# Rope tables by packet from DRAM, weight splits two steps earlier, the residual loaded at the start

### What does this kernel compute?

```python
pos = cache_seqlens[:, None] + jnp.arange(seqlen)[None, :]
q = _rope(_rmsnorm(jnp.einsum('bsd,ed->bse', x, Wq).reshape(bsz, seqlen, HQ, D), q_norm_w), pos)
k = _rope(_rmsnorm(jnp.einsum('bsd,ed->bse', x, Wk).reshape(bsz, seqlen, HK, D), k_norm_w), pos)
v = jnp.einsum('bsd,ed->bse', x, Wv).reshape(bsz, seqlen, HK, D)
k_all = jnp.repeat(jnp.concatenate([k_cache[block_table].reshape(bsz, L, HK, D), k], axis=1), rep, axis=2)
v_all = jnp.repeat(jnp.concatenate([v_cache[block_table].reshape(bsz, L, HK, D), v], axis=1), rep, axis=2)
scores = jnp.einsum('bqhd,bkhd->bhqk', q, k_all) * SCALE   # cache keys past cache_seqlens masked
o = jnp.einsum('bhqk,bkhd->bqhd', jax.nn.softmax(scores, axis=-1), v_all)
x = jnp.einsum('bse,de->bsd', o.reshape(bsz, seqlen, HQ * D), Wo)   # then seven more layers, residual x
```

### What does the change do?

The rope tables are built in `y` (and x is first loaded into `xs`), stored to DRAM and read back as one packet of 256 KB for each step into a new two-slot tile `tab`; VectorE fills its first two slots by copies. The first two x packets are stored, and pieces 8 and 9 loaded, ahead of the masks. The residual load stands behind the stores of x, ahead of the cycles. `AHEAD` is 10, and the first split falls into cycle -2 where it fell into cycle 0. ScalarE's wait for the mask store is gone.

```diff
-AHEAD = 8
+AHEAD = 10
+    tab_scr = nc.dram_tensor("tab_scr", (NB, P, 4 * P), F32, kind="Internal").ap()
+    tab = sb("tab", [P, 2, 4, P])
-    x_raw = y[:, :]
+    x_raw = xs[:, :]
-    tables = xs[:, :].rearrange("p (b f n) -> p b f n", b=NB, f=4)
+    tables = y[:, :].rearrange("p (b f n) -> p b f n", b=NB, f=4)
-    def is_split(n):
-        return NB <= n < STEPS
@@ sync
+        def packet_tab(t):
+            sp.dma_start(tab[:, t % 2, :, :], tab_scr[t % NB]).then_inc(tab_land[t % 2], 16)
         sp.wait_ge(mask_done, 2)
         sp.dma_start(mask_scr, sq[0:NB, :, :].rearrange("p a b -> p (a b)")).then_inc(scr_mask, 16)
+        sp.wait_ge(tab_done, 4)
+        sp.dma_start(tab_scr.rearrange("b p n -> p b n"), tables.rearrange("p b f n -> p b (f n)")).then_inc(scr_tab, 16)
+        for b in range(2):
+            sp.dma_start(x_scr[b].rearrange("p (a n) -> p a n", a=2), x_split(b).bitcast(F32)).then_inc(scr_x[b], 16)
+        piece(NB)
+        piece(NB + 1)
         sp.wait_ge(scr_mask, 16)
         for t in range(2):
             packet_mask(t)
-        sp.wait_ge(tab_done, 4)
-        piece(NB)
-        piece(NB + 1)
         for b in range(2, NB):
             sp.wait_ge(x_lo, b + 1)
             sp.dma_start(x_scr[b].rearrange("p (a n) -> p a n", a=2), x_split(b).bitcast(F32)).then_inc(scr_x[b], 16)
-        for b in range(2):
-            sp.dma_start(x_scr[b].rearrange("p (a n) -> p a n", a=2), x_split(b).bitcast(F32)).then_inc(scr_x[b], 16)
+        sp.dma_start(xs[:, :], io["x"]).then_inc(res_in, 16)
         for c in CYCLES:
+            if is_step(c + 1) and is_step(c + 3):
+                sp.wait_ge(dve_rq, c + 2)
+                if c < 0:
+                    sp.wait_ge(scr_tab, 16)
+                packet_tab(c + 3)
-            if is_split(c + AHEAD) and is_split(c + AHEAD + 2):
+            if is_step(c + AHEAD + 2):
                 sp.wait_ge(act_w, split_of(c + AHEAD))
                 sp.wait_ge(dve_w, split_of(c + AHEAD))
                 piece(c + AHEAD + 2)
...
-        sp.wait_ge(dve_rq, STEPS)
-        sp.dma_start(xs[:, :], io["x"]).then_inc(res_in, 16)
         sp.wait_ge(res_in, 16)
@@ scalar
-        act.wait_ge(scr_mask, 16)
...
-            if is_split(c + AHEAD):
+            if is_step(c + AHEAD):
                 act.wait_ge(w_land[c % 2], landed(c + AHEAD) - landed(NB) + 16)
@@ vector
+        for b in range(2):
+            link(dve.tensor_copy(tab[:, b, :, :], tables[:, b, :, :]))
         def rope(t, heads, first, n, src):
             def table(i, lo_, hi_):
-                return tables[:, t % NB, i:i + 1, lo_:hi_].to_broadcast([P, n, hi_ - lo_])
+                return tab[:, t % 2, i:i + 1, lo_:hi_].to_broadcast([P, n, hi_ - lo_])
...
             if turn:
+                if c >= 1:
+                    dve.wait_ge(tab_land[(c + 1) % 2], landed(c - 1))
...
                 if c - 2 < NB:
+                    dve.wait_ge(scr_tab, 16)
                     dve.tensor_copy(cols, ps[:, PS_O:PS_O + D_MODEL]).then_inc(dve_y, 1)
...
-            if is_split(c + AHEAD):
+            if is_step(c + AHEAD):
                 dve.wait_ge(act_w, split_of(c + AHEAD))
                 lo(piece_cols(c + AHEAD, 1), w_raw[:, c % 2, :], piece_cols(c + AHEAD, 0), dve_w)
```

More of the change, by code:

```diff
@@ L120, in attention @@
     tok = sb("tok", [P, 2])
-    page_in, len_in, norm_in, scr_mask = (sem(n) for n in ("page_in", "len_in", "norm_in", "scr_mask"))
+    page_in, len_in, norm_in, scr_tab, scr_mask = (sem(n) for n in ("page_in", "len_in", "norm_in", "scr_tab", "scr_mask"))
     x_in, scr_x, first_w = ([sem(f"{name}{i}") for i in range(NB)] for name in ("x_in", "scr_x", "first_w"))
     res_in = sem("res_in")
-    x_land, mask_land, w_land = pair("x_land"), pair("mask_land"), pair("w_land")
+    x_land, tab_land, mask_land, w_land = pair("x_land"), pair("tab_land"), pair("mask_land"), pair("w_land")
     k_land, v_land = pair("k_land"), pair("v_land")
```

### What did one profiled run look like?

The page is one execution under the profiler, slowest core; times in us unless marked ns, Lnnn a source line. Parts: engine busy times, 40 slices in busy tenths (PEclk is TensorE's granted clock), DMA queues, the critical chain, the costliest instruction groups (busy, mean ns, idle before and its releaser), DMA issues. The chain is left out here.

```text
span 1909.3 us, 27244 instructions
## 1 busy us (share of the span) xinstructions
PE 1785.1 (93%) x9657; PEld 1533.4 (80%) x9657; DVE 1249.8 (65%) x2488; ACT 887.4 (46%) x2200; POOL 851.1 (45%) x835
## 2 busy tenths in 40 slices
PE   3999999999999999999999987996999967998998
PEld 3888888888888888888888865884888845877876
DVE  8788888888888888888888865644433335322322
ACT  4566666666666666666666543523101013322321
POOL 6777777777777777777776713200000002000000
PEclk9999999999999999999999987998699978997997
DMA  7333333333332333333332214412211031210210
GB/s 249 118 96 102 102 100 105 91 106 98 104 105 92 106 97 105 96 101 104 99 92 83 68 52 181 176 45 88 89 44 44 0 138 40 77 49 17 82 55 22
DMA packets 58485, 172.67 MB, mean 90 GB/s; under 512 B 14160, under 2 KB 14800, under 8 KB 54272
## 3 DMA queue, kind: packets, MB, share of 16 engines
q1 hardware_dynamic: 40608, 126.15, 19.3%
q0 software_dynamic: 17760, 45.02, 8.3%
HBM read 164.80 MB, written 6.31 MB: 90 GB/s over the span
## 5 line engine op out<-in xcount | busy, mean ns | idle before, releaser
L451 ACT ACTIVATE att_pt<-att_ps 128x512 fp32r<-128x512 f32 x320 | 191.3, 598 | 307.1 <-PE att_ps L342 307.0
L326 PE MATMUL att_ps<-att_w,att_x_pk 128*128 128x512 f32 (+1 forms) x1536 | 303.8, 348 | 28.4 <-DVE att_w L553 20.0
L553 DVE TENSOR_TENSOR att_pt<-att_ps,att_pt 128x512 fp32r<-128x512 f32 x320 | 220.8, 690 | 132.8 <-ACT att_pt L451 132.6
L288 POOL DMA_INDIRECT att_v_raw<-in_v_cache,att_idx_all x256 | 265.7, 1038 | 77.9 <-issue 77.3
L335 PE MATMUL att_ps<-att_kt,att_qt 128*128 128x320 f32 x1536 | 286.8, 322 | 3.5 <-DVE att_qt L553 3.0
L326 PEld LDWEIGHTS att_ps<-att_w,att_x_pk 128*128 128x128 f32 x1536 | 239.1, 192 | 56.7 <-issue 22.6
L288 POOL DMA_INDIRECT att_k_raw<-in_k_cache,att_idx_all x256 | 251.4, 982 | 71.8 <-issue 68.8
L348 PE MATMUL att_ps<-att_pt,att_v 128*128 128x512 f32 x960 | 279.8, 400 | 3.5 <-DVE att_pt L553 3.5
L335 PEld LDWEIGHTS att_ps<-att_kt,att_qt 128*128 128x128 f32 x1536 | 226.4, 189 | 3.9 <-DVE att_qt L553 3.2
L493 ACT ACTIVATE att_prob<-att_prob,att_low 128x640 f32<-128x640 f32 x256 | 211.2, 825 | 21.7 <-DVE att_low L636 21.7
L636 DVE CUSTOM_DVE_ANT_0 att_prob<-att_ps,att_mask 128x640 f32<-128x640 f32 x256 | 208.3, 814 | 0.5 <-PE att_ps L335 0.5
(11 more groups left out here) (295 smaller groups left out, 2651.4 us busy)
## 6 DMA issues: line engine op xcount, KB each, us to landing
att_x_pk<-x_scr SPq DMA_DIRECT2D x62, 512.0 KB, 3.8
att_mask<-mask_scr SPq DMA_DIRECT2D x64, 320.0 KB, 3.6
att_w_raw<-in_w_all SPq DMA_DIRECT2D x56, 320.0 KB, 3.0
y<-in_w SPq DMA_DIRECT2D x20, 768.0 KB, 4.3
mid_m_raw<-in_mask SPq DMA_DIRECT2D x8, 1024.0 KB, 5.0
moe_e_raw<-in_w_exp SPq DMA_DIRECT2D x8, 1024.0 KB, 4.8
att_k_raw<-in_k_cache,att_idx_all POOLq DMA_INDIRECT x256
att_v_raw<-in_v_cache,att_idx_all POOLq DMA_INDIRECT x256, 2.8
```

Source lines behind the costliest of these rows:

```text
L288: pool.indirect_dma_start(out=raw[:, t % 2, k, :], out_offset=None, in_=rows, in_offset=bass.IndirectOffsetOnAxis(ap=idx_all[:, t, k:k + 1 ...
L326: mm = pe.matmul(ps[:, out:out + n], x_pk[:, t % 2, a, k, :], weights(t, b, col + k * n, n), start=(i == 0 and k == 0), stop=(i == 2 and k ...
L451: act.activation(out, src, ACT.Copy).then_inc(done, 1)
L553: dve.tensor_tensor(out, src, high.bitcast(F32), ALU.subtract).then_inc(done, 1)
```

### How fast was the old version?

| | |
|---|---|
| median of 3 runs | 1912.32 us (1911.08 to 1913.56) |
| profiled execution | 1911.08 us, span 1909.3 us |
| TensorE matmul busy | 1785.1 us, 93% |
| VectorE, ScalarE, GpSimd busy | 65%, 46%, 45% |
| DMA | 172.67 MB, mean 90 GB/s |
| attention stage | 0 to 1155 us of the span |

### What was predicted before the run?

The prediction took TensorE to bound the steady stretch and the startup, through its DMA queue, to set the change: +17 + 0 + 0 gives 1929 us, range 1920 to 1938, with 0.92 for slower.

### What happened to the run time?

Slower: a run takes 0.96% more time than it did.

The changed kernel took 1930.73 us (median of 4 runs, 1926.47 to 1932.99) against 1911.70 us for the kernel before in the same comparison: a ratio of 1.0096, 95% interval 1.0077 to 1.0115. It is slower by about 18 us. The profiled execution took 1929.61 us, its span is 1927.8 us.

The account below looks back on a forecast made before the run.

Parts of the forecast that it names:

- Where the time is set: From 110 us to the attention stage's end TensorE is busy 1036 of 1050 us, nothing to shorten; the startup sets the time.
- The wait for piece 8: Startup: piece 8, behind 2.1 MB table store and 1.05 MB x packets, lands near 39 us; step 0 moves about 15 us.
- The packet behind the residual: Startup: 5.1 MB queued from 50.5 us, residual 6 us of it; step 2's packet lands near 66 us, third projection 17 us later.
- The sum: Whole kernel: +17 us for the startup, 0 for the steady stretch, 0 for the residual load leaving the end, 1929 us.
- The way to the other side: Queue interleaves, piece 8 near 30 us, startup loses about 5 us, earlier splits regain half of 14 us: 1910 us; faster 0.03.

### Why was the prediction right?

The prediction was 1929 us, slower; the kernel took 1930.73 us against 1911.70 us, a ratio of 1.0096 with an interval of 1.0077 to 1.0115. The main cause of the loss is the startup: the one DMA queue carries 4.2 MB more (a store of the rope tables and the load of the residual) ahead of data that the first steps need, and the first weight split stands in front of ScalarE's squares of step 0 and waits for its piece behind that store. The third projection, which ends the last long wait of the startup, began at 66.82 us where it had begun at 49.13 us, 17.7 us later, and the next stage began 17.5 us later. In the kernel before, the changed one and six kernels that carry parts of the change, the way from the third projection to the next stage took 1104.5 to 1106.8 us, so what the startup loses is all that differs there.

**Where the time is set.** The prediction took the steady part as bound by TensorE, with nothing for earlier splits to shorten and little for rope packets to disturb, and the startup as what counts. From 80 to 1080 us TensorE is busy for all of every 200 us, at a clock of 1.00, in both kernels; here are the stretches of the kernel before and then of the changed one (us, PE busy, granted clock, DMA share, GB/s):

```profile
80.00:280.00 200.00, 200.00 (x1213) 1.00 0.33 100
...
880.00:1080.00 200.00, 200.00 (x1214) 1.00 0.30 91
1080.00:1155.00 75.00, 63.52 (x333) 0.91 0.14 45
```

```profile
80.00:280.00 200.00, 200.00 (x1212) 1.00 0.36 114
...
880.00:1080.00 200.00, 200.00 (x1216) 1.00 0.34 107
1080.00:1172.00 92.00, 81.04 (x441) 0.93 0.11 33
```

The 62 rope packets raise the DMA share from 0.33 to 0.36 and take nothing from TensorE.

**The wait for piece 8,** the first weight piece to be split. The prediction put it behind the stores of the tables and of the first x packets, had it land near 39 us and the work of step 0 move by 15 us. ScalarE began the split at 37.97 us, after 15.73 us of idling, and the squares moved by 14.2 us, from 24.43 to 38.62 us. With the pieces issued ahead of those stores the squares began at 30.25 us and the kernel took 1922.36 us. With `AHEAD = 10` as the only change to the kernel before, the piece had nothing ahead of it and still arrived 7.5 us after ScalarE asked for it; that kernel took 1916.98 us, a ratio of 1.0026 (1.0013 to 1.0038). So about half of the wait is the order of the queue, and the other half is that the piece can't be loaded before the tables are done with its buffer, at 26.7 us, and is then there 3.2 us later (the prediction allowed about 3), while the split now wants it at 22 us.

**The packet behind the residual.** The prediction counted the stores and loads ahead of the x packet of step 2 at 344 GB/s, 6 us of them for the residual, and had the packet land near 66 us. TensorE got it at 66.82 us; from 49 us until then the queue ran at 349 GB/s. With the residual load alone put back at the end the third projection began at 59.75 us, 7.1 us earlier, and the kernel took 1920.15 us. With the splits at 8 steps the same edit gained 5.5 us, with pieces 8 and 9 loaded ahead of the stores 5.2 us. The Trainium skill, in DMA: Bandwidth & Descriptors under "Queues, rings and completion order", has each DMA engine consume the descriptors of a ring in order. The traces agree: issued at 44.2, 44.1 and 44.0 us, the same packet was waited for until 49.1 us in the kernel before, until 53.5 us with the tables by packet alone, and until 59.0 us with the residual load ahead as well. In the changed kernel the two packets issued behind the residual took 12.3 and 13.2 us from issue to landing, against 3.7 to 4.9 us for those between 40 and 72 us in the kernel before:

```profile
DMA to landing us min/median/max: 12.3/12.7/13.2
```

**The sum.** The prediction's terms were +17 us for the startup and 0 for the rest. The pieces of the change, put on one after the other, give the start of the third projection as 49.13 us, then 53.47 us with the tables by packet, 58.96 us with the residual early as well, 66.82 us with the splits 10 steps ahead as well: 4.3, 5.5 and 7.9 us. The medians of those kernels rise in like steps above the kernel before of their own comparison: 3.7, 10.2 and 19.0 us. The 17 us were 0.7 us short at the third projection and 1 to 2 us short of the time.

**The way to the other side.** The strongest rival in the prediction had the queue interleave its transfers, so that piece 8 lands near 30 us, and the earlier splits win back half of 14 us of idle time in the steady stretch. Neither came. The piece landed near 38 us. The prediction had placed this idle time wrongly: none of it is in the steady stretch of the kernel before, as TensorE idles for 11.5 of the 75 us behind 1080 us, in the last cycles, where no weights are split in either kernel, and for the rest at the start of the next stage. Their longest waits of TensorE, for the low part of the attention output, are the same 7.2 us in three waits before and after, as this row of the changed kernel shows:

```profile
PE att_ps L370 <- DVE att_ot L559: 7.2, 3, 3.2
```

What remains loose is the last microsecond or so: the span grew by 18.5 us and the start of the next stage by 17.5 us, in one execution of each; no experiment went after that. In the six kernels that carry parts of the change, the rise of the median differs from the shift of the next stage by up to 2.4 us, so the times alone don't carry single microseconds.

### What carries over to other kernels?

When a load is moved to the start of a kernel, cost it by the queue: add up the bytes that stand ahead of each transfer the first steps wait for, and divide by the rate that the trace shows for a full queue. A load of 2.1 MB that was issued 54 us before the next stage, off its path, cost 5 to 7 us when it was moved to the start. A prefetch distance that also moves the first use of a buffer ahead of critical work in the same engine's program costs the wait for that buffer once: with this distance as the only change ScalarE waited 7.5 us and the third projection began 6.8 us later. It gave nothing back where TensorE was already always busy.

### What did the runs show of the hardware?

- The full queue moved more than the 344 GB/s of the kernel before: 399 GB/s over 11 us in the changed kernel with pieces 8 and 9 loaded ahead of the stores, and 408 GB/s over 11 us in the changed kernel with the splits back at 8 steps, with stores and loads mixed. The Trainium skill, in DMA: Bandwidth & Descriptors under "Where 436 GB/s comes from", puts the HBM side of such transfers near 358 GB/s, which it works out as one core's half of the 716 GB/s of a stack; these stretches, with one core at work, lie above it.

```profile
49.00:60.00 11.00, 1.04 (x3) 0.85 (x4) 2.75 (x5) 0.68 (x2) 7.68 (x8) 0.50 1.03 408
```

- The same 12 matmuls of 512 columns took 2.97 to 5.49 us in the startups. Nearly the same idle time ahead of them did not give the same clock: in the kernel before they took 4.58 us after 2.4 us of idling, at a granted clock of 0.63, and in the changed kernel with the splits back at 8 steps 2.97 us after 2.5 us, at 1.00. In the changed kernel the third projection took 4.91 us at a granted clock of 0.58, and the fourth 3.00 us at 1.00: mostly the lower level (1.2 GHz) after 9.4 us of waiting, the higher one (2.4 GHz) once the work was steady. The kernel before paid nearly the same at its third projection (5.07 us), so it cancels in the comparison. The rows, of the kernel with the splits back at 8 steps and then of the changed one:

```profile
29.44 2.97 PE L336 MATMUL att_ps<-att_w,att_x_pk 128*128 128x512 f32 x12 [2.48 <-DVE att_rb L634]
```

```profile
83.33 3.00 PE L333 MATMUL att_ps<-att_w,att_x_pk 128*128 128x512 f32 x12
```
